# Two cross-attention layers with expert layers: the second layer's preparation placed inside the attention of the first

## The edit

Both layers' units stand in one row of 32 (eight virtual blocks `vb`), each with the next unit's maxima, also across the border. Work that stood between the layers is spread over units: the norms and queries of block `vb+1` in the units of block `vb`, the expert layer of block `vb-1` in groups 1 to 3 of block `vb`, the second layer's keys (`KJOB`) and values (`VPAIR`) in units of the first layer. The inverse root of the norm is made on GpSimd (POOL) by three Newton steps from a bit pattern, instead of a root on ACT and a reciprocal on DVE; the normed tokens are made there too, and so are the expert bias terms. Small products are cut into four column tiles of 32. The loops of ACT, DVE and POOL are unrolled. At the start only the first block of x and the first query weights are loaded ahead of the first queries; other weights follow behind the key stacks.

```diff
+    JOBS = [("q", 0), ("q", 1), ("k", 0), ("k", 1), ("q", 2), ("k", 2), ("q", 3), ("k", 3)] + [("q", vb) for vb in range(4, NB)]
+    KJOB = {(0, 2): (0, 3, 5), (0, 3): (1, 3, 5), (1, 3): (2, 8, 9), (2, 3): (3, 8, 9)}
+    VPAIR = {(0, 4): 0, (0, 6): 1, (0, 8): 2, (2, 7): 3, (3, 7): 4, (6, 8): 5, (10, 8): 6}
...
-            sp.dma_start(xs[:, :, :], x_dram).then_inc(s_x, 16)
+            sp.dma_start(xs[:, 0:4, :], x_dram[:, 0:4, :]).then_inc(s_x, 16)
+            sp.dma_start(wq[:, :, :], L0_xattn_q_w.rearrange("(c p) n -> p c n", p=P)).then_inc(s_wq, 16)
...
+            store_k(0)
+            sp.wait_ge(s_kst[0], 16)
+            stack_k(0, 0)
+            stack_k(0, 1)
+            stack_q(0)
...
+            ones_k(1)
+            sp.dma_start(xs[:, 4:NT, :], x_dram[:, 4:NT, :]).then_inc(s_xrest, 16)
+            load_kv(sp, wkv[1], 0, L1_xattn_Wk, L1_xattn_bk, C, s_w)
...
+            def norm(kind, vb):                      # POOL
+                pool.wait_ge(s_var, n + 1)
+                link(pool.tensor_scalar(y, y, SEED, None, ALU.mult))
+                for _ in range(3):
+                    link(pool.tensor_tensor(a, y, y, ALU.mult))
+                    link(pool.tensor_tensor(t_, a, var_, ALU.mult))
+                    link(pool.tensor_scalar(a, t_, -0.5, 1.5, ALU.mult, ALU.add))
+                    link(pool.tensor_tensor(y, y, a, ALU.mult))
...
+                for t in range(4):
+                    ins = pool.tensor_scalar(xn[:, t, :], xs[:, 4 * b + t, :], mv[:, w, t, 0:1], y[:, t:t + 1],
+                                             ALU.subtract, ALU.mult)
+                ins.then_inc(s_xn, 1)
...
+            def product(out, lhsT, rhs, **flags):    # PE
+                width = out.shape[0]
+                for c0 in range(0, width, COLS):
+                    c1 = min(c0 + COLS, width)
+                    ins = pe.matmul(out[c0:c1], lhsT[:, c0:c1], rhs, tile_position=(0, c0), **flags)
+                return ins
...
-                    if kt in (4, 6) and prep is not None:
-                        project_q(prep, (kt - 4) // 2)
...
+                    if g == 1 and vb + 1 < NB:
+                        if kt in (3, 4):
+                            turn_tokens("q", vb + 1, kt - 3)
+                        if kt in (6, 8):
+                            project_q(vb + 1, (kt - 6) // 2)
+                    if g == 2 and vb > 0:
+                        if kt in (3, 4):
+                            turn_tokens("f", vb - 1, kt - 3)
+                        if kt == 6 and vb <= QB:
+                            gate_logits(vb - 1)
+                        if kt == 6 and vb > QB:
+                            route_logits(vb - QB - 1)
+                    if g == 3 and 0 < vb <= QB:
+                        if kt == 3:
+                            gate_places(vb - 1)
+                        if kt in (5, 7):
+                            expert_out(vb - 1, (kt - 5) // 2)
+                    if (vb, g) in KJOB and kt in KJOB[vb, g][1:]:
+                        key_job(KJOB[vb, g][0], KJOB[vb, g].index(kt, 1) - 1)
+                    if (u, kt) in VPAIR:
+                        value_pair(VPAIR[u, kt])
...
+            for u in range(NU):
+                unit(u)
+            weigh(NU - 1, KT - 1)
+            turn_attn()
+            turn_back(0)
+            turn_back(1)
+            project_out(NB, 0)
+            project_out(NB, 1)
+            turn_tokens("f", NB - 1, 0)
+            pe.wait_ge(s_xa, 2 * NB)
+            turn_tokens("f", NB - 1, 1, bank=PVB)
+            route_logits(QB - 1)
...
-            first_queries(1)
-            attention(1)
...
+                            if g == 0 and vb + 1 < NB and kt in (10, 11, 12):      # DVE
...
+                                if kt < 12:
+                                    stats("q", vb + 1, 2 * (kt - 10), 2 * (kt - 9))
+                                else:
+                                    variance("q", vb + 1)
...
+                            if g == 2 and 0 < vb <= QB:
+                                if kt == 7:
+                                    gate_mark(vb - 1)
+                                if kt == 10:
+                                    gate_value(vb - 1)
+                            if g == 3 and 0 < vb <= QB:
+                                if kt == 4:
+                                    gate_gain(vb - 1)
+                                if kt in (6, 8):
+                                    add_expert(vb - 1, (kt - 6) // 2)
```

More of the change, by code:

```diff
@@ new lines, in store_k, with stack_k @@
+            def store_k(c):
+                sp.wait_ge(s_kparts, len(KB) * (c + 1))
+                sp.dma_start(k_scr[0, :, c * P:(c + 1) * P, :].rearrange("s p m -> p s m"),
+                             kparts[:, c, :, :]).then_inc(s_kst[c], 16)
+            def stack_k(layer, g):
+                for b, part in enumerate(KPART):
+                    sp.dma_start(ks[HD * b:HD * (b + 1), 4 * g:4 * g + 4, :],
+                                 k_scr[layer, part, 64 * g:64 * (g + 1), :].rearrange("(h d) m -> d h m", d=HD)).then_inc(s_kstack[g], 16)
@@ new lines, in ones_k, with stack_q @@
+            def ones_k(half):
+                h0 = half * H // 2
+                sp.dma_start(ks[MAXROW:ROWS, h0:h0 + H // 2, :].rearrange("p h m -> p (h m)"),
+                             ones_scr.rearrange("n p q -> (n p q)")[0:H // 2 * M].partition_broadcast(3)).then_inc(s_krows, 16)
+            jparts, jst = Count(), Count()
+            def stack_q(vb):
+                b = vb % QB
+                sp.wait_ge(s_jparts, jparts.next(NC))
+                for part in range(3):
+                    sp.dma_start(q_scr[part, :, b * 512:(b + 1) * 512].rearrange("(c p) q -> p c q", p=P),
+                                 parts[:, part, :, :]).then_inc(s_jst, 16)
+                sp.wait_ge(s_jst, jst.next(48))
+                q0 = (vb & 1) * (H * 512)
+                for r, part in enumerate(QPART):
+                    sp.dma_start(Qs[HD * r:HD * (r + 1), q0:q0 + H * 512].rearrange("p (h q) -> p h q", h=H),
+                                 q_scr[part, :, b * 512:(b + 1) * 512].rearrange("(h d) q -> d h q", d=HD)).then_inc(s_qstack, 16)
@@ new lines, in store_k1 @@
+            def store_k1(n):
+                k0, kn = KB[n]
+                sp.wait_ge(s_jparts, jparts.next(NC))
+                for part in range(3):
+                    sp.dma_start(k_scr[1, part, :, k0:k0 + kn].rearrange("(c p) m -> p c m", p=P),
+                                 parts[:, part, :, 0:kn]).then_inc(s_jst, 16)
+                jst.next(48)
+            store_k(0)
[3 more added lines that the diff above has]
+            stack_q(0)
@@ L381, in stack_k @@
[L381 to L433, removed]
@@ new lines, in _ @@
+            for vb in range(NB):
+                for g in range(G):
+                    if g == 1 and vb == 4:
+                        sp.wait_ge(s_pj, 2 * QB)
+                        sp.dma_start(wo[:, :, :], L1_xattn_Wo.rearrange("(c p) n -> p c n", p=P)).then_inc(s_wo2, 16)
+                    u = G * vb + g
+                    if vb * G + g - 1 in range(G * (QB - 1), G * QB):
+                        old = u - 1 - G * (QB - 1)
+                        if old == 0:
+                            sp.wait_ge(s_jst, jst.now())
+                        sp.wait_ge(s_sc, 4 * KT * u)
+                        stack_k(1, old)
+                    if g == 1 and vb + 1 < NB:
+                        stack_q(vb + 1)
+                        if vb == 2:
+                            sp.wait_ge(s_jt, NC * (JOBS.index(("q", 3)) + 1))
+                            sp.dma_start(wq[:, :, :], L1_xattn_Wq.rearrange("(c p) n -> p c n", p=P)).then_inc(s_wq2, 16)
+                    if g == 1 and vb > QB:
+                        store_x(vb - QB - 1)
+                    if g == 2 and vb > QB:
+                        store_normed(vb - QB - 1)
+                    if (vb, g) in KJOB:
+                        store_k1(KJOB[vb, g][0])
@@ L521, in max_parts @@
                 pool.tensor_tensor(mparts[:, r, 0:k, 2], z8, b, ALU.subtract).then_inc(s_mp, 1)
[L523 to L540, removed]
-                max_parts(2)
[L542 to L546, removed]
-                        for r in range(NR):
-                            max_parts(r)
-                    turns.close()
-                for g in range(3):
-                    for r in range(NR):
-                        max_parts(r)
@@ new lines, in _ @@
+            for n in range(4):
+                low_k(n)
+            norm("q", 0)
+            low_k(4)
+            low_k(5)
+            low_part()
+            low_k(6)
+            low_k(7)
+            max_parts(0)
+            max_parts(1)
+            pool.wait_ge(s_w, 16 * 13)
+            add_bias(0)
+            for u in range(NU):
+                vb, g = u // G, u % G
+                more = u + 1 < NU
+                max_parts(2)
```

(243 more changed lines are left out.)

684 lines of the change are left out of this document (267 added, 417 removed).

## What the kernel has to compute

```python
# N = 2048 tokens of C = 256, M = 1601 context rows of 192, 16 heads of 16, 8 experts
x = x + attention0(layernorm(x), ctx)          # softmax(q k^T / 4) v, then a projection
x = x + ffn0(layernorm(x))
x = x + attention1(layernorm(x), ctx)
x = x + ffn1(layernorm(x))

def ffn0(h):                                   # one expert matrix, top-1 gate with capacity
    logits = h @ w_gate
    gate, best = max(softmax(logits)), argmax(logits)
    kept = (cumsum(one_hot(best), axis=0) - 1)[best] < 100   # running count over the tokens
    return gate * kept * (h @ w_expert + b_expert)

def ffn1(h):                                   # each of 8 experts picks its best 512 tokens
    G, I = top_k(sigmoid(h @ Wg).T, 512)
    out = (gelu(h[I] @ W1 + b1) @ W2 + b2) * G
    return scatter_add(out at I)
```

## Baseline

| what | value |
|---|---|
| median of 3 runs | 1855.24 us (1852.18 to 1855.34) |
| the profiled execution, its span | 1851.3 us, 1849.4 us |
| PE, DVE, ACT, POOL busy | 90%, 70%, 59%, 13% of the span |
| mean granted TensorE clock | 0.925 of full speed |
| first layer's units | 117.8 to 738.6 us |
| between the layers | 738.6 to 886.4 us |
| second layer's units | 886.4 to 1516.0 us |
| last norms, routing, experts | 1516.0 to 1849.4 us |

### One profiled run, no edit

The page is one execution under the profiler, slowest core; times in us unless marked ns, Lnnn a source line. Parts: engine busy times, 40 slices in busy tenths (PEclk is TensorE's granted clock), DMA queues, the critical chain, the costliest instruction groups (busy, mean ns, idle before and its releaser), DMA issues.

```text
span 1849.4 us, 51289 instructions
## 1 busy us (share of the span) xinstructions
PE 1667.7 (90%) x20396; PEld 787.6 (43%) x20396; DVE 1289.8 (70%) x2879; ACT 1092.9 (59%) x2058; POOL 247.2 (13%) x641
## 2 busy tenths in 40 slices
PE   6599999999999999747999999999999983599997
PEld 3233444344344443532434444443344432276765
DVE  5398997898889893545888979978898926522211
ACT  4147876777777778321677767877777871122121
POOL 4031000100100000102110001001000000123332
PEclk8579999999999999865899999999999996599999
DMA  8900300300030000662030003002100005034342
GB/s 186 138 10 19 37 3 3 53 3 2 20 36 2 2 2 2 111 93 23 2 51 5 2 3 53 2 3 44 12 2 3 2 2 204 23 75 131 91 115 23
DMA packets 52945, 73.65 MB, mean 40 GB/s; under 512 B 4106, under 2 KB 44689, under 8 KB 52562
## 3 DMA queue, kind: packets, MB, share of 16 engines
q1 hardware_dynamic: 46552, 61.90, 17.4%
q0 software_dynamic: 6144, 8.39, 2.6%
HBM read 50.62 MB, written 19.66 MB: 38 GB/s over the span
## 4 chain that ended last, share of the span: by engine, by line
PE 83%; DMA 5%; DVE 4%; issue 3%; ACT 3%; POOL 1%; SPq 1%; DVEq 0%; ACTq 0%; POOLq 0%
PE ps L698 21%; PE ps L714 20%; PE ps L670 20%; PE ps L967 6%; PE ps L986 6%; PE ps L652 2%; PE ps L739 2%; DMA query_stack<-q_parts_scratch 1%; PE ps L681 1%; DMA w_out<-in_L_xattn_Wo_dram 1%; PE ps L621 1%; DMA k_parts_scratch<-key_stack 1%; ACT probs_or_tokens L1072 1%; PE ps L724 1%; DMA q_parts_scratch<-parts 1%
## 5 line engine op out<-in xcount | busy, mean ns | idle before, releaser
L1271 DVE TENSOR_REDUCE max_of_chunks<-ps 128x1 f32<-128x401 f32 x2048 | 1042.0, 568 | 203.6 <-PE ps L670 176.0
L1072 ACT ACTIVATE probs_or_tokens<-ps 128x512 f32<-128x512 f32 (+1 forms) x1664 | 876.7, 598 | 271.7 <-PE ps L698 255.4
L670 PE MATMUL ps<-key_stack,query_stack 96*32 96x401 bf16 x8192 | 730.1, 350 | 43.6 <-DMA query_stack<-q_parts_scratch 28.0
L698 PE MATMUL ps<-query_stack,key_stack 99*32 99x512 bf16 x6528 | 653.9, 385 | 12.6 <-ACT probs_or_tokens L1072 6.3
L714 PE MATMUL ps<-probs_or_tokens,values_and_ones 128*32 128x512 f32 (+1 forms) x3328 | 447.9, 604 | 1.6 <-ACT probs_or_tokens L1072 1.4
L670 PEld LDWEIGHTS ps<-key_stack,query_stack 96*32 96x32 bf16 x8192 | 241.5, 96 | 390.2 <-DVE max_of_chunks L1271 248.0
L698 PEld LDWEIGHTS ps<-query_stack,key_stack 99*32 99x32 bf16 x6528 | 195.9, 97 | 282.4 <-ACT probs_or_tokens L1072 102.2
L517 POOL TENSOR_TENSOR max_parts<-zero_column,max_work 128x4 bf16<-128x4 f32 (+1 forms) x96 | 20.0, 208 | 990.9 <-DVE max_work L1276 990.9
L967 PE MATMUL ps<-query_stack,key_stack 128*128 128x512 f32 x256 | 115.8, 608 | 0.7 <-ACT query_stack L1182 0.7
L714 PEld LDWEIGHTS ps<-probs_or_tokens,values_and_ones 128*32 128x32 f32 (+1 forms) x3328 | 87.2, 110 | 67.5 <-ACT probs_or_tokens L1072 25.4
L1187 ACT ACTIVATE key_stack<-ps,bias_columns 128x512 f32<-128x512 f32 x64 | 44.0, 687 | 119.0 <-PE ps L967 119.0
(11 more groups left out here) (164 smaller groups left out, 917.8 us busy)
## 6 DMA issues: line engine op xcount, KB each, us to landing
key_stack<-in_L_ffn_W_dram SPq DMA_DIRECT2D x16, 1024.0 KB, 9.6
query_stack<-q_parts_scratch SPq DMA_DIRECT2D x48, 256.0 KB, 8.8
key_stack<-k_parts_scratch SPq DMA_DIRECT2D x24, 400.2 KB, 13.9
q_parts_scratch<-parts SPq DMA_DIRECT2D x24, 256.0 KB, 2.5
k_parts_scratch<-key_stack SPq DMA_DIRECT2D x4, 1200.8 KB, 10.0
x_resident<-in_x_dram SPq DMA_DIRECT2D x1, 2048.0 KB, 10.1
normed_tokens_scratch<-probs_or_tokens SPq DMA_DIRECT2D x4, 512.0 KB, 9.2
out_dram<-x_resident SPq DMA_DIRECT2D x1, 2048.0 KB, 11.7
```

The source lines that it names most:

```text
L670: ins = pe.matmul(ps[c0:c0 + COLS, bank, 0:MC], Qs[0:MAXROW, q0 + c0:q0 + c0 + COLS], ks[0:MAXROW, h, m0:m0 + MC], start=True, stop=True, ...
L698: ins = pe.matmul(ps[c0:c1, SCB + bank, :], ks[0:ROWS, h, kt * P + c0:kt * P + c1], Qs[0:ROWS, q0:q0 + 512], start=True, stop=True, tile_p ...
L1072: act.activation(probs[0:r, par, j, :], ps[0:r, SCB + bank_of(4 * kt + j)[0], :], ACT.Exp, scale=SCALE).then_inc(s_exp, 1)
L1271: dve.tensor_reduce(mpart[:, r, (n - first) // 4, n % 4:n % 4 + 1], ps[:, bank_of(n)[0], 0:MC], AX.X, ALU.max).then_inc(s_mx, 1)
```

## Forecast, written ahead of the run

TensorE was taken to set the pace in the units, so added work costs close to its TensorE time. 1855 - 148 + 8 + 71 + 14 - 12 - 3 = 1785 us; unrolled loops give back 15: 1770 us, range 1735 to 1805.

## On the chip

The kernel now needs 2.3% less time.

The changed kernel takes 1808.61 us (1808.06 to 1813.19) beside 1853.71 us for the kernel before: a ratio of 0.9765, 95% interval 0.9742 to 0.9789. It is faster by 2.4%, about half of what was forecast; its time lies just above the range.

A forecast was written before the change was run, and what follows sets the result against it.

The forecast's parts named there:

- The stretch between the layers: Between the two layers' units: 147.80 us at a mean clock of 0.68, TensorE idle for 46, forecast to go.
- What goes into the units: Key, expert and routing products, value tiles, transposes and gate work in the units: about 71 us at TensorE's price.
- the border's unit: The unit at the border between the layers, now with maxima: forecast to grow by about 8 us.
- Bubbles of 14 us: In the units: 14 us added as VectorE rises towards 90% and the one spare bank is handed on more often.
- 15 us back from the loops: Unrolled loops: their turns leave gaps of about 3 us, so unrolling may give back 15 us.
- The strongest way to slower: In 32 units, late GpSimd norms and gate steps delaying VectorE's maxima cost some 5 us each: 1930 us; slower, chance 0.05.
- The start: Before the units: store of first query parts falls from 15.17 to about 3 us with weights later; 12 us go.
- The tail: After the last unit: norms of one block instead of four win some 3 us.

## Looking back

### Why the prediction was wrong, and where it held

The main cause of the measured outcome: the 147.8 us between the two layers went, and the work put into the units costs 78.7 us of TensorE's time there; 30 us more were given back, as stalls of two kinds and the half clock behind them outweighed what the unrolled loops saved. With GpSimd's low bf16 parts of the next queries made after its split of the row maxima (the join of maxima, which TensorE waits for) and the query loads spaced, and nothing else changed, the kernel took 1752.69 us in place of 1808.61.

- **The stretch between the layers goes whole (-148 us):** right. It was a chain of serial steps at a mean clock of 0.68, and nothing of it is left. When the first layer's last unit was again left without maxima and the 64 stood alone, the kernel took 25.8 us more, 1834.37 us; so about 26 us of the gain are maxima that run beside a unit. The rest, over 100 us, is by subtraction keys, norms, expert layer, loads and queries, as nothing else of the border was put back.
- **What goes into the units costs its TensorE time (71 us, and 8 for the border's unit):** right. 78.7 us were measured, and 79 in the kernel without the stalls, beside 79 forecast. That it came so near is in part luck: the single prices were off both ways, a block's turn of eight transposes 1.2 us for 0.9, a product in column tiles 1.73 us for 1.91.
- **Bubbles of 14 us, and 15 us back from the loops:** this is the step that failed, by the first of its two terms. The loops' gaps did go: 2.0 to 2.4 us at four turns, each with a spell of half clock, 15.6 us together. But in place of -1 us the idle time and half clock rose by 30, so the bubbles, put at 14 us, measured about 45. The prediction summed durations and did not follow one GpSimd program through a unit: with queries made two tiles later, the low part waits 5.96 us for ScalarE ahead of the join of maxima, and TensorE waits 2.1 us for the join, seven times. Moving the low parts behind the joins alone gave 28.8 us. Nor did it look at what stops TensorE where no engine holds it: five stops of 2.4 to 5 us and one of 1 us stood behind bursts of query loads, and spacing these loads alone gave 32.8 us.
- **The strongest way to slower, GpSimd and the gate steps holding up the units by 5 us each:** GpSimd did hold up TensorE, but in seven units of 32 by its order, not by the time of the norms; the kernel stayed faster.
- **The start, -12 us:** the wrong size; 3 us came. The store of the query parts shrank from 15.17 to 3.7 us as forecast, but the parts were ready 7.3 us later. Most of this, 6.1 us, is statistics that began later; what held them back stays open. The way from there to the query product, with the norm on GpSimd, took 1.9 us more. A normed tile of 128x256 takes 1.22 us there and took 0.53 on VectorE. The Trainium skill's "Trainium Architecture — The Big Picture" (The five engines, in one table) puts GpSimd at half of VectorE's speed on streamed elements, and this trace, at 2.3 times the duration, agrees. This part is read from the traces, not tried.
- **The tail, -3 us:** 0.4 us came. Behind the last unit, GpSimd took 8.55 us from its first step to the last normed tile of the one block left (1490.99 to 1499.54), where the kernel before, with all four blocks to norm, had its first four normed tiles 3.0 us after the start of the root on ScalarE and VectorE (1532.46 to 1535.50). This too is read from the traces.

How far each kind of stall reaches is not exact: the gains of the two edits, 28.8 and 32.8 us, sum to more than the 55.9 of both, by less than the 8.4 us over which the runs with both edits spread.

### What to carry to other kernels

Work moved from a serial stretch into a full pipeline should be charged its time on the engine that sets the pace; here that price held within a few us. What it does not hold is the order on the helper engines: after such a move, follow each one's program through one stage, and put no step that waits for a late input ahead of one that the pace-setting engine needs sooner. Spread large loads over the stage that hides them, even where they have time to spare.

### What the runs showed of the hardware

TensorE can be stopped by DMA traffic that it has no wait for. Behind bursts of six loads of 256 KB, issued within about 3 us, the 16 KB instruction packets came 14 to 22 us apart in place of 6 to 10. TensorE stopped for 2.4 to 5 us at five of seven bursts, for 1 us at one and not at all at one; with the loads 5 us apart it did not stop so at any. The burst is shown as the cause by that run; that the late packets are the link was read from their times, and what spares a burst its stop is open.

The Trainium skill's "Runtime: NRT & Kernel Launch" (Instruction fetch mechanics) says that an engine's sequencer fetches its instructions over a DMA queue of its own, in blocks of 16 KiB, and that crossing a block is mostly hidden. The packets here have that size, and in stretches of the units without loads no stop of this kind stands at them; beside the bursts the measurement differs, with stops of up to 4.95 us.

A gap of 2.1 us in the midst of full work was followed by half clock: six of the seven gaps at the joins of maxima had a spell of 3.4 us behind them. Without the gaps and the stops the clock stood at 1.00 over the 1308 us of the units, but for the first 5.5, which still belong to the half clock of the start. So a wait of 2.1 us on TensorE with such a spell cost 3.8.
